# Who makes the opening layer's normalised rows, and when: a four-layer graph network on one core

**Profile.** One profiled execution on the slowest core, in us unless ns is written; L12 is line 12 of the kernel. 1 busy time (PEld: TensorE's weight loads), 2 busy tenths in 40 slices (PEclk: granted clock), 3 DMA queues, 4 the chain that ended last, 5 costly groups with the idle time before them and its releaser, 6 DMA issues.

```text
span 2124.5 us, 62668 instructions
## 1 busy us (share of the span) xinstructions
PE 1960.0 (92%) x22393; PEld 1770.5 (83%) x22393; DVE 1495.2 (70%) x3079; ACT 1213.0 (57%) x3193; POOL 143.0 (7%) x120
## 2 busy tenths in 40 slices
PE   1289999999999999999998999999998878999997
PEld 1279999999999999999998777777887867888854
DVE  8588888888888888888885666666886457000066
ACT  5376666666666666666663888888996643000042
POOL 4700000000000000000000000000000053000021
PEclk7589999999999999999999999999999989999999
DMA  8331222222222222222224333333686169988722
GB/s 234 92 126 71 102 76 101 81 96 87 89 93 83 100 76 102 74 102 74 102 74 142 136 132 131 131 131 131 215 314 223 52 213 356 368 305 301 263 72 75
DMA packets 184485, 304.21 MB, mean 143 GB/s; under 512 B 12641, under 2 KB 135958, under 8 KB 184174
## 3 DMA queue, kind: packets, MB, share of 16 engines
q1 hardware_dynamic: 180506, 290.74, 38.9%
q0 software_dynamic: 3904, 12.50, 1.9%
HBM read 202.70 MB, written 100.48 MB: 143 GB/s over the span
## 4 chain that ended last, share of the span: by engine, by line
PE 82%; ACT 5%; DVE 4%; issue 3%; DMA 3%; POOL 1%; DVEq 1%; ACTq 1%; SPq 0%; POOLq 0%
PE ps L907 26%; PE ps L999 21%; PE ps L896 11%; PE ps L890 7%; PE ps L991 6%; PE ps L977 3%; PE ps L1188 2%; ACT edge_area L1355 1%; PE ps L1066 1%; POOL edge_area L728 1%; PE ps L1163 1%; DMA hs<-node_rows 1%; PE ps L1074 1%; ACT edge_area L1293 1%; ACT big L1361 1%
## 5 line engine op out<-in xcount | busy, mean ns | idle before, releaser
L1355 ACT CAST edge_area<-ps 128x392 f16<-128x392 f32 x784 | 408.1, 520 | 392.9 <-PE ps L890 392.9
L907 PE MATMUL ps<-big,rows_area 128*128 128x128 f32 x4802 | 577.0, 277 | 0.0
L907 PEld LDWEIGHTS ps<-big,rows_area 128*128 128x128 f32 x4802 | 551.9, 192 | 0.0
L896 PE MATMUL ps<-edge_area 128*128 128x98 f16 x6272 | 418.9, 209 | 0.0
L1361 ACT COPY big<-ps 128x392 f32<-128x392 f32 x784 | 418.0, 533 | 0.5 <-PE ps L896 0.3
L1859 DVE TENSOR_TENSOR edge_area<-lo_pair,carry 128x1024 f16<-128x1024 f16 x392 | 276.5, 705 | 133.2 <-PE ps L896 131.9
L896 PEld LDWEIGHTS ps<-edge_area 128*128 128x128 f16 x6272 | 333.2, 98 | 0.0
L890 PE MATMUL ps<-edge_area 128*128 128x98 f16 x3136 | 277.4, 210 | 27.6 <-DVE edge_area L1865 14.3
L999 PE MATMUL ps<-big,agg 128*128 128x256 f16 (+1 forms) x2450 | 278.8, 271 | 0.0
L999 PEld LDWEIGHTS ps<-big,agg 128*128 128x128 f16 x2450 | 232.3, 98 | 25.6
L890 PEld LDWEIGHTS ps<-edge_area 128*128 128x128 f16 x3136 | 190.4, 98 | 44.4 <-DVE edge_area L1865 17.3
(11 more groups left out here) (256 smaller groups left out, 1754.2 us busy)
## 6 DMA issues: line engine op xcount, KB each, us to landing
big<-edge_counts SPq DMA_DIRECT2D x315, 448.0 KB, 5.2
edge_counts<-edge_area SPq DMA_DIRECT2D x49, 1568.0 KB, 5.5
agg<-edge_counts SPq DMA_DIRECT2D x21, 448.0 KB, 6.5
hs<-node_rows POOLq DMA_DIRECT2D x14, 448.0 KB, 4.3
edge_area<-x_stream SPq DMA_DIRECT2D x14, 448.0 KB, 4.0
node_rows<-rows_area SPq DMA_DIRECT2D x1, 3136.0 KB, 13.0
agg_s<-node_rows SPq DMA_DIRECT2D x49, 64.0 KB, 4.8
agg_s<-in_x SPq DMA_DIRECT2D x49, 64.0 KB, 1.8
```

The costliest lines, as they stand in the source:

```text
L896: last = mm(pair_of(p_weight[s % 4], c), sources_of(slot, r, c), cells_of(oh, slot, r, c), start=(c == 0 and oh is oh_whi), stop=(c == 3 a ...
L907: last = mm(p_sum, h0[:, n, :], w32[:, par, n, :], start=(n == 0), stop=(n == NB - 1))
L1355: nc.scalar.copy(store_slot[:, par, :, cols], p_count[s % 2]).then_inc(sem("count_taken"), 1)
```

**Old kernel.**

| what | value |
|---|---|
| time, median of 3 runs | 2127.67 us (2126.1 to 2128.21) |
| the profiled execution: its own time, its span | 2126.4 us, 2124.5 us |
| granted TensorE clock, mean of the span | 0.966 |
| busy: TensorE, VectorE, ScalarE, GpSimd | 92%, 70%, 57%, 7% |
| chain that ended last: TensorE, ScalarE, VectorE | 82%, 5%, 4% |
| busy from 0 to 91 us: TensorE | 18.1 of 91 us |
| busy from 91 to 130 us: TensorE, VectorE, ScalarE | 17.4, 32.5, 21.7 of 39 us |
| busy from 130 to 170 us: TensorE, VectorE, ScalarE | 39.9, 31.3, 26.0 of 40 us |

**Task.**

```python
h = jnp.maximum(_layernorm(x, axis=-1), 0.0)          # x: 6250 x 128, float32
msg = edge_weight[:, None] * h[src]                    # 206250 edges, sorted by dst
neighbor = jax.ops.segment_sum(msg, dst, num_segments=6250)
out = neighbor @ W1.T + b1 + (h * neighbor) @ W2.T + b2
x = x + jax.nn.leaky_relu(out, negative_slope=0.2)
# three more layers follow: SAGE mean with GELU and graph norm, clique mean, gated recurrent unit
```

**Change tried.** ScalarE takes blocks 0 to 12 before it converts the first tile's records and 13 to 29 before it converts the second's; VectorE takes 30 to 41 before the first tile's keys and 42 to 48 after its low weights. VectorE's means and variances (`row_scales`), its `row_shifts` and ScalarE's square root go ahead of the first tile's records. GpSimd makes none, and half 0 has none. `h0_ready` still counts to 2.

```diff
@@ -80,7 +80,8 @@
 SCANNED = (0, 3, 6, 9, 12)
 SIGNED = (1, 2, 4, 5, 7, 8, 10, 11, 13)
 KNOWN = (0, 1, 3, 2, 6, 4, 5, 7, 9, 12, 8, 10, 11, 13)
-ACT_ROWS = 24
+ACT_ROWS = (13, 30)
+DVE_ROWS = (42, NB)
 
 
 def build_gnn(nc, A, out):
@@ -730,12 +731,6 @@
                             in_offset=bass.IndirectOffsetOnAxis(ap=edge_idx[:, g, s:s + 1], axis=1),
                         ).then_inc(sem(f"rec_in{n}"), 16)
 
-            pool.wait_ge(sem("ln_scaled"), 1)
-            for b in range(ACT_ROWS, NB):
-                nc.gpsimd.tensor_scalar(h0[:, b, :], h0[:, b, :], rstd0[:, b:b + 1], shift0[:, b:b + 1], ALU.mult, ALU.add)
-            pool.drain()
-            nc.gpsimd.tensor_scalar(h0[:, ACT_ROWS:NB, :], h0[:, ACT_ROWS:NB, :], 0.0, None, ALU.max).then_inc(
-                sem("h0_ready"), 1)
             pool.wait_ge(sem("order_known"), 1)
             order = pool.value_load(any_order[0:1, 0:1], min_val=0, max_val=1)
 
@@ -1319,13 +1314,22 @@
                 act.wait_ge(sem("flipped"), n * 4 + step + 1)
                 from_tab(lambda t, v: nc.scalar.copy(t, v), tabs[tab], *TILES[n], side).then_inc(sem(f"tab_taken{side}"), 1)
 
+            def h0_rows(first, last):
+                for b in range(first, last):
+                    done = nc.scalar.activation(h0[:, b, :], h0[:, b, :], ACT.Relu, bias=shift0[:, b:b + 1],
+                                                scale=rstd0[:, b:b + 1])
+                return done
+
+            act.wait_ge(sem("ln_var"), 1)
+            nc.scalar.activation(rstd0, rstd0, ACT.Sqrt).then_inc(sem("ln_std"), 1)
+            act.wait_ge(sem("ln_scaled"), 1)
+            h0_rows(0, ACT_ROWS[0])
             act.wait_ge(sem("w_scale_ready"), 1)
             high_parts(0, *TILES[0])
             take_table(0, 0, LO)
             take_table(0, 1, KEY)
             take_table(0, 2, WHI)
-            act.wait_ge(sem("ln_var"), 1)
-            nc.scalar.activation(rstd0, rstd0, ACT.Sqrt).then_inc(sem("ln_std"), 1)
+            h0_rows(*ACT_ROWS).then_inc(sem("h0_ready"), 1)
             high_parts(1, *TILES[1])
             take_table(0, 3, WLO)
             take_table(1, 0, LO)
@@ -1333,18 +1337,6 @@
             act.wait_ge(sem("order_known"), 1)
             order = act.value_load(any_order[0:1, 0:1], min_val=0, max_val=1)
 
-            def h0_rows(first, last):
-
-                for b in range(first, last):
-                    done = nc.scalar.activation(h0[:, b, :], h0[:, b, :], ACT.Relu, bias=shift0[:, b:b + 1],
-                                                scale=rstd0[:, b:b + 1])
-                if last == ACT_ROWS:
-                    done.then_inc(sem("h0_ready"), 1)
-
-            def h0_all():
-                act.wait_ge(sem("ln_scaled"), 1)
-                h0_rows(0, ACT_ROWS)
-
             def take_supergroup(h, par, i, s):
                 if s == 0:
 
@@ -1371,11 +1363,9 @@
                 act.wait_ge(sem("weighed"), h + 3)
                 nc.scalar.activation(sum_s[par], p_sum, ACT.Copy, scale=w_unit[:]).then_inc(sem("sum_taken"), 1)
 
-            def take_half(h, par, i, summed=True, normed=True, rows=False):
+            def take_half(h, par, i, summed=True, normed=True):
                 for s in range(SGS):
                     take_supergroup(h, par, i, s)
-                    if rows:
-                        h0_rows(s * ACT_ROWS // SGS, (s + 1) * ACT_ROWS // SGS)
                     if s == 0 and summed:
                         take_sum(h - 2, par)
                     if s == 3 and normed:
@@ -1387,8 +1377,7 @@
                 act.sem_inc(sem("flip_copied"), 2)
                 act.sem_inc(sem("count_taken"), 2)
                 act.sem_inc(sem("weight_taken"), 4)
-                act.wait_ge(sem("ln_scaled"), 1)
-                take_half(0, 0, 0, False, False, True)
+                take_half(0, 0, 0, False, False)
                 take_half(1, 1, 0, False, False)
                 take_half(2, 0, 1, True, False)
                 take_half(3, 1, 1, True, False)
@@ -1471,7 +1460,7 @@
                 count_block(NBLK - 1, 0, NBLK // 2, False, NSUB // 2)
 
             act.sem_inc(sem("sum_taken"), 1)
-            branch(act, order, both(h0_all, rows_any), count_sorted)
+            branch(act, order, rows_any, count_sorted)
             branch(act, order, idle, count_pieces)
 
             def gelu(i):
@@ -1759,10 +1748,20 @@
                 dve.wait_ge(sem("flipped"), n * 4 + step + 1)
                 from_tab(lambda t, v: V.tensor_copy(t, v), tabs[tab], *TILES[n], 1).then_inc(sem("tab_taken1"), 1)
 
+            def h0_rows(first, last):
+                for b in range(first, last):
+                    V.tensor_scalar(h0[:, b, :], h0[:, b, :], rstd0[:, b:b + 1], shift0[:, b:b + 1], ALU.mult, ALU.add)
+                dve.drain()
+                return V.tensor_scalar(h0[:, first:last, :], h0[:, first:last, :], 0.0, None, ALU.max)
+
+            dve.drain()
+            row_scales()
+            row_shifts()
+            dve.drain()
+            h0_rows(ACT_ROWS[1], DVE_ROWS[0])
             keys(0, *TILES[0])
-            row_scales()
             low_weights(0, *TILES[0])
-            row_shifts()
+            h0_rows(*DVE_ROWS).then_inc(sem("h0_ready"), 1)
             keys(1, *TILES[1])
             low_weights(1, *TILES[1])
             keys_missed()
```

**After the run.** The edit hardly moved the run time (-0.29%).

| | before | after |
|---|---|---|
| median, range, runs | 2127.93 us, 2126.1 to 2129.68, 7 | 2120.89 us, 2119.76 to 2124.24, 7 |
| the profiled execution: its own time, its span | 2126.4, 2124.5 us | 2120.42, 2118.7 us |
| TensorE, VectorE busy from 91 to 130 us | 17.4, 32.5 us | 26.1, 34.9 us |
| first weighing matmul | 133.25 us | 119.96 us |

By the medians the kernel is 7.0 us faster, where 11.8 were forecast; the ratio is 0.9971 with a 95% interval of 0.9959 to 0.9982, which is 4 to 9 us. The start of the kernel gave more than the forecast, 13.3 us at the first weighing. The question is where almost half of it went afterwards.

The account below looks back on a forecast made before the run. TensorE was taken to set the pace from the first weighing on, waiting before it. Weighing 12.7 us earlier, less 0.9 us for held gathers, gives 11.8 us: 2115.8 us, range 2112.8 to 2119.5.

Parts of the forecast that it names:

- TensorE sets the pace from the first weighing on, so what brings it forward should be kept to the end: From the first weighing matmul at 133.25 us TensorE, 90 to 99% busy, sets the pace; an earlier start is kept.
- 6.5 us come back from VectorE's first one-hot operation: Before the first weighing: without GpSimd's 8.31 us maximum beside it, this operation takes 0.69 instead of 7.17 us.
- Half 0 then runs at VectorE's 2.04 us a duo of supergroups, and the first weighing comes at 120.5 us: Without ScalarE's 24 rows in the first half, VectorE paces it; the first weighing comes 12.7 us earlier than 133.25 us.
- ScalarE's 17 rows ahead of the second tile just fit at 0.41 us each: ScalarE's idle 5.40 us plus 1.5 us of moved square root and table just hold them, or fall some tenths short.
- VectorE's new work ahead of the first keys: Moments, square root, VectorE's 12 rows and ScalarE's 13 should fit VectorE's idle 9.24 us before the first gathers land.
- VectorE's new operations hold the gathers back by 0.9 us: At the kernel's start, two maxima and 19 short operations delay the issue of gathers, costing 0.9 us in all.
- The strongest rival: 21 VectorE operations hold gathers 0.7 us each, 15 us; start 2 us later, kernel 2130 us; chance of slower 0.02.

**Why the prediction was wrong.**

**The main cause of the measured outcome.** The change starts the first layer's weighing (TensorE's products of the weights with the normalised rows) 13.3 us earlier (133.25 to 119.96 us). Two sources of about equal size give this: GpSimd's maximum no longer stretches VectorE's first one-hot operation, and ScalarE no longer makes rows in half 0. The later stages give back almost half, mostly by a pause of GpSimd and by collisions of its additions with VectorE's blend: 7.0 us are left (2127.93 to 2120.89 us, ratio 0.9971, 0.9959 to 0.9982). The forecast was 2115.8 us, in a range from 2112.8 to 2119.5.

**TensorE sets the pace from the first weighing on, so what brings it forward should be kept to the end: this step failed.** The sum had no term for a later loss. The step held for 1000 us, with a lead of 13.2 us at the first and 13.1 us at the last weighing. A busy share of 92% says nothing of the stages where other engines end the waits. There the lead went in three parts, by the profiled executions, 7.5 us in all:

- *2.3 us near 1700 us.* GpSimd, whose later code is unchanged, pauses 4.10 us between two additions instead of 0.84 us, and VectorE waits 2.01 us for it. With 26 memsets in the place of the 26 removed row operations the pause is 0.83 us again, so the number of GpSimd's instructions ahead decides, not their work. Runtime: NRT & Kernel Launch, the page of the Trainium skill, says under "Instruction fetch mechanics" that an engine's instructions are fetched in blocks of 256 and that a branch out of the loaded window stalls until a block has come; by that rule, moving the code by 26 places can move such a stall. The trace agrees in that only the first pass of the loop has the long pause (0.53 us in the second, 0.24 in the third). But the source has a drain and no branch between the two additions, and a 16 KB packet of an instruction queue lies 4 to 5 us behind the first addition in kernels with either pause, so no run shows that the pause is a fetch.
- *About 3.5 us in the last stage.* VectorE's blend (the last operation of each step's new hidden state) takes 1.09 us, but 2.8 to 2.9 us if GpSimd's 2.07 us addition of the output bias began before it, by 0.1 to 0.2 us in most cases and at most 1.1 us. This happened in 5 of 7 steps instead of 3, and such a step takes 14.5 to 15.2 us instead of 13. With the additions left out the kernels stand at 2122.91 and 2112.24 us, 10.7 us apart; with the additions moved behind the blend, at 2123.51 and 2115.42 us, 8.1 us apart. So the race accounts for 1 to 4 us of the lost gain, by the medians. In the profiled executions of both pairs the stretching is gone, but the lead loses 1.9 to 2.0 us elsewhere, near 1795 us, where TensorE waits 2.1 to 2.2 us for a transfer; 7.6 and 7.4 us are left at the last output product instead of 5.9. Why the transfer is late is open. SBUF — State Buffer, a page of the Trainium skill, says under "SBUF: two separate sides" that a GpSimd operation that reads SBUF and a VectorE operation with two SBUF inputs contend for one pair of ports, which the first holds for its whole instruction. The trace agrees with it: the loser ends about when both times have run one after the other (2.07 + 1.09 us from 2036.68 gives 2039.84, it ended at 2039.69).
- *1.7 us from longer steps.* Steps without a stretched blend take 13.2 to 13.3 us after the change and 12.97 us before. Taking the additions out, moving them, or restoring GpSimd's instruction count with memsets leaves this as it is. But it was gone with GpSimd's rows put back and VectorE's taken out (12.96 to 12.97 us), and nearly gone with half 0's rows put back (12.99 to 13.05 us). In both, ScalarE makes 24 rows, as before the change, and not 30. ScalarE's tanh, which begins 0.31 us behind VectorE's addition in the changed kernel, begins 0.21 to 0.22 us behind it in these two, and VectorE's subtraction 0.27 us behind the tanh instead of 0.39. This points to what the change does to ScalarE's and VectorE's programs; which of the two it is, and by what mechanism, is open. These few tenths may also be what lets GpSimd win the race more often.

**6.5 us come back from VectorE's first one-hot operation: right in size.** It takes 0.69 instead of 7.17 us, and starts at 97.07 us, against 97.12 before. With GpSimd's rows put back alone (both kernels without the additions), the weighing moves from 119.9 to 126.5 us, 6.6 us, though there about half comes another way: VectorE's keys are slowed beside GpSimd's multiply-adds (7.70 instead of 1.90 us), and the one-hot operation only by 3.0 us. The time rises by only 4.0 us (2112.24 to 2116.19): GpSimd's later pause is short again, which gives back 2.3 us, and so are the last stage's steps.

**Half 0 then runs at VectorE's 2.04 us a duo of supergroups, and the first weighing comes at 120.5 us: right.** The duos follow each other by 2.03 us, and the weighing came at 119.96. With ScalarE's rows back in half 0 alone (again without the additions) it came at 127.0 us, and the kernel took 2119.09 us, 6.9 us more.

**ScalarE's 17 rows ahead of the second tile just fit at 0.41 us each: right.** They took 6.64 us, 0.39 each, and left 0.40 us. VectorE's new work ahead of the first keys fits too, with 2.16 us left of its 9.24 us.

**VectorE's new operations hold the gathers back by 0.9 us: not so.** One gather took 1.11 instead of 0.95 us beside VectorE's maximum, and the second tile came at 80.22 us, against 80.25 before. This hid part of the later loss: the start gained 13.3 us and not 11.8. Of the difference 0.9 us is this term, and 0.5 us is that the weighing came sooner than the 120.5 us worked out.

**The strongest rival,** gathers held 0.7 us by each of VectorE's 21 new operations and a slower kernel, did not occur either.

**What to carry to other kernels.**

A gain at the start of a long kernel isn't a gain at its end: compare the same instruction's start in both traces at each stage, and the place where the lead shrinks shows where to look for the cause. Look ahead, in unchanged stages, for operations of GpSimd and VectorE that begin within some tenths of a microsecond of each other; if the slower may win, tie it behind the other, as one altered wait did here (the changed kernel went from 2120.89 to 2115.42 us, measured on different occasions). Where an unchanged loop changes its time, compare the "issue" pauses: here the number of instructions ahead of it was worth 2.3 us.

**What the runs showed of the hardware that was not expected.**

- Removing 26 instructions from GpSimd's program made a pause 1600 us later grow from 0.84 to 4.10 us, in four kernels out of four, and 26 memsets that take 1.3 us together undid it, in two out of two.
- VectorE's six strided key operations took 1.90 us alone, 3.45 us partly beside GpSimd's multiply-adds, and 7.70 us when all ran beside them.
- The blend and the addition read different tensors, and the order of their starts decided whether 1.09 us became 2.8 to 2.9 us; operations with one input in PSUM beside the same addition kept their time (2.21 us for two).
